# Half 0's query minimum and subtraction on GpSimd, and another order of bias rows, centring and root product in the layers

## The edit

GpSimd makes half 0's minimum and subtraction at the head of each layer, ahead of its roots; half 1's stays on VectorE. Half 0's first norm is centred after GpSimd's root product has been let go first, and scaled at once. TensorE lets the key bank's bias rows go at the exponential of the keys and the query bank's at the query sum, not both at the denominator; half 1's come ahead of the feed-forward's first chunk. A counter is merged with another to free a semaphore.

```diff
 # GpSimd
             def layer(l):
+                pool.wait_ge(S_["f_qe"], l * 2 + 1)
+                nc.gpsimd.tensor_scalar(z(0, 4), z(0, 4), 1.0, 1.0, ALU.min, ALU.subtract).then_inc(S_["f_ls"], 1)
                 if l > 0:
                     root(norm_count(l - 1, 1, 1) + 2, 1)
 # VectorE
-            def queries(h, s, less):
-                own.after(less)
-                return own.mark(V.scalar_tensor_tensor(z(h, 11), ps[h][:, 0, :], col(V_BQ, s), z(h, 4), ALU.add, ALU.max))
-
-            def denominator(h, summed, q_done):
-                own.after(max(summed, q_done))
+            def queries(l, h, s, less=None):
+                if less is None:
+                    dve.wait_ge(S_["f_ls"], l + 1)
+                else:
+                    own.after(less)
+                V.scalar_tensor_tensor(z(h, 11), ps[h][:, 0, :], col(V_BQ, s), z(h, 4), ALU.add, ALU.max
+                                       ).then_inc(S_["f_qd"], 1)
+
+            def denominator(l, h, summed):
+                dve.wait_ge(S_["f_qd"], l * 2 + (h + 1))
+                own.after(summed)
...
                 k_done = keys(l, 0)
-                less = queries_less(l, 0)
                 summed = key_sums(0, k_done)
-                denominator(0, summed, queries(0, s, less))
+                queries(l, 0, s)
+                denominator(l, 0, summed)
...
                 moments(0, own.n)
-                centred = centred_rows(l, 0, 0)
-                q_done = queries(1, s, queries_less(l, 1))
-                scale(l, 0, 0, centred)
-                denominator(1, key_sums(1, keys(l, 1)), q_done)
+                scale(l, 0, 0, centred_after_root(l, 0, 0))
+                queries(l, 1, s, queries_less(l, 1))
+                denominator(l, 1, key_sums(1, keys(l, 1)))
 # TensorE
             def biases(l, h, s):
-                pe.wait_ge(S_["f_den"], l * 2 + (h + 1))
+                pe.wait_ge(S_["f_ke"], l * 2 + (h + 1))
+                bias_rows(h, 2, 1, s)
+                pe.wait_ge(S_["f_qd"], l * 2 + (h + 1))
                 bias_rows(h, 0, 0, s, range(TILES // 2))
-                bias_rows(h, 2, 1, s)
...
                 turns(l, 0, 0)
+                biases(l, 1, s)
                 scaled(l, 0, 0)
-                for c in range(2):
+                for c in range(3):
                     ffn_in(l, 0, s, c)
-                biases(l, 1, s)
-                ffn_in(l, 0, s, 2)
                 attn_out(l, 1, s)
```

More of the change, by code:

```diff
@@ L302, in network @@
         names = """ld_rb p_rb p_pool p_own ld_const ld_ids ld_x ld_rows0 ld_rows ld_a1 ld_a ld_b ld_cat ld_d ld_gv ld_e ld_f0 ld_f1 ld_g ld_h st_out
-            dve k_mem p_mm p_mmc p_keyb p_hot
+            dve k_mem p_mm p_mmc p_hot
             p_gw
@@ L308, in network @@
             e_xl e_w e_hid e_hi e_lo e_acc e_accc e_accd e_gx e_p1 e_p1c e_p2 e_p2c e_sum e_g1 e_g1c e_g2 e_gw e_gl e_ge e_out
-            f_q f_k f_v f_ke f_qe f_ln f_den f_ratio f_u f_o f_og f_tr f_x f_y f_ft f_w1 f_h f_w2 f_w2g
+            f_q f_k f_v f_ke f_qe f_ln f_qd f_ls f_den f_ratio f_u f_o f_og f_tr f_x f_y f_ft f_w1 f_h f_w2 f_w2g
             g_res g_tr g_xf
@@ L663, in _ @@
             copy(batch_cols[:, :, :].rearrange("p a b -> p (a b)"), ps[0][:, 2, 0:3 * B], "p_mmc")
-            act.wait_ge(S_["p_keyb"], 1)
+            act.wait_ge(S_["p_hot"], 5)
             for h in HALVES:
@@ L994, in _ @@
             dve.wait_ge(S_["p_mmc"], PREP["rope"])
-            V.tensor_scalar(key_bias[:, :], vmask[:, 0:QUAD:HD], rope_bias[:, 1:2], None, ALU.mult).then_inc(S_["p_keyb"], 1)
+            V.tensor_scalar(key_bias[:, :], vmask[:, 0:QUAD:HD], rope_bias[:, 1:2], None, ALU.mult).then_inc(S_["p_hot"], 1)
             for h in HALVES:
@@ L1923, in leaf_output @@
                 if n == 0:
-                    pe.wait_ge(S_["p_hot"], 5)
+                    pe.wait_ge(S_["p_hot"], 6)
                 for h in HALVES:
```

## The program it belongs to

```python
fmap = lambda t: jax.nn.elu(t) + 1.0
for i in range(NUM_BLOCKS):            # 8
    residual = x
    Q = fmap(x @ Wq[i] + bq[i])
    K = fmap(x @ Wk[i] + bk[i])
    value = x @ Wv[i] + bv[i]
    KV = jnp.einsum('nsh,nsh->nh', K, value)
    Ksum = jnp.sum(K, axis=1)
    Z = 1.0 / (Q * Ksum[:, None, :] + EPS_ATTN)
    V = Q * KV[:, None, :] * Z
    attn_out = gelu(V @ Wo[i] + bo[i])
    x = _ln(attn_out + residual, ln1_s[i], ln1_b[i])
    residual = x
    h = gelu(x @ W1[i] + b1[i])
    ff_out = gelu(h @ W2[i] + b2[i])
    x = _ln(ff_out + residual, ln2_s[i], ln2_b[i])
```

## The kernel as it stood

| | |
|---|---|
| time, median of 3 runs | 631.35 us (630.35 to 632.39) |
| the profiled execution | 631.18 us, span 629.3 us |
| TensorE products busy | 572.5 us (91%) |
| VectorE busy | 432.4 us (69%) |
| ScalarE busy | 337.4 us (54%) |
| GpSimd busy | 118.7 us (19%) |
| chain that ended last | PE 72%, DVE 20%, ACT 4%, issue 4% |

### One profiled run, no edit

One profiled execution on the slowest core, in us unless ns is written; L12 is line 12 of the kernel. 1 busy time (PEld: TensorE's weight loads), 2 busy tenths in 40 slices (PEclk: granted clock), 3 DMA queues, 4 the chain that ended last, 5 costly groups with the idle time before them and its releaser, 6 DMA issues.

```text
span 629.3 us, 9476 instructions
## 1 busy us (share of the span) xinstructions
PE 572.5 (91%) x3262; PEld 409.3 (65%) x3276; DVE 432.4 (69%) x1041; ACT 337.4 (54%) x554; POOL 118.7 (19%) x98
## 2 busy tenths in 40 slices
PE   9677899999978989989897989899899998899997
PEld 4566677888854646555473746565477887477887
DVE  4899536577488677675758586676756577598954
ACT  4074234344435676565766575665744444298742
POOL 0320240232200120113111221111011663100000
PEclk9989999999999999999999999999999999799999
DMA  4123803630005001010101000010000000000001
GB/s 108 53 60 71 251 4 110 140 72 1 1 0 168 0 11 42 1 52 1 50 0 50 0 20 31 0 50 0 2 1 1 1 0 1 0 2 0 2 1 35
DMA packets 43995, 21.90 MB, mean 35 GB/s; under 512 B 14704, under 2 KB 41067, under 8 KB 43958
## 3 DMA queue, kind: packets, MB, share of 16 engines
q1 hardware_dynamic: 43958, 21.42, 12.9%
HBM read 20.82 MB, written 0.52 MB: 34 GB/s over the span
## 4 chain that ended last, share of the span: by engine, by line
PE 72%; DVE 20%; ACT 4%; issue 4%; POOL 0%; DVEq 0%; POOLq 0%
PE ps L1783 10%; PE ps L1703 9%; PE ps L1789 9%; PE ps L1685 9%; PE ps L1914 5%; PE ps L1940 4%; PE ps L1740 3%; PE ps L1761 3%; PE ps L1436 3%; PE ps L1947 2%; PE ps L1769 2%; ACT cf L641 2%; PE ps L1429 2%; DVE zr L1184 2%; PE ps L1599 1%
## 5 line engine op out<-in xcount | busy, mean ns | idle before, releaser
L736 ACT ACTIVATE zr<-ps 128x512 fp32r<-128x512 f32 x96 | 57.4, 598 | 81.3 <-PE ps L1685 77.8
L1184 DVE SCALAR_TENSOR_TENSOR zr<-ps,zr 128x512 fp32r<-128x512 f32 x96 | 64.6, 689 | 49.2 <-ACT zr L736 48.8
L541 POOL TENSOR_TENSOR rstd<-mv,minus_half 128x4 f32<-128x4 f32 x34 | 42.9, 1261 | 267.9 <-DVE mv L937 267.9
L1789 PEld LDWEIGHTS ps<-wl,z 128*128 128x128 f32 x512 | 64.1, 192 | 17.5 <-issue 9.6
L1783 PE MATMUL ps<-cf,wl 128*128 128x512 f32 x128 | 65.3, 612 | 6.9 <-ACT cf L641 6.9
L1789 PE MATMUL ps<-wl,z 128*128 128x128 f32 x512 | 68.4, 276 | 0.0
L808 ACT ACTIVATE z<-ps,vl 128x512 f32<-128x512 f32 x64 | 43.0, 687 | 25.8 <-PE ps L1783 25.7
L1703 PE MATMUL ps<-zr 128*128 128x512 f32 x144 | 47.5, 412 | 8.1 <-DVE zr L1184 7.8
L1436 PE MATMUL ps<-filler 128*128 128x512 bf16 x195 | 50.6, 398 | 1.8 <-POOL filler L530 0.9
L1740 PE MATMUL ps<-cf,wl 128*128 128x512 f32 x96 | 44.6, 600 | 6.1 <-ACT cf L641 6.1
L1685 PE MATMUL ps<-zr 128*128 128x512 f32 x144 | 45.6, 398 | 1.5 <-DVE zr L1112 1.5
(11 more groups left out here) (267 smaller groups left out, 1168.2 us busy)
## 6 DMA issues: line engine op xcount, KB each, us to landing
wl<-in_L_attn_W SPq DMA_DIRECT2D x16, 256.0 KB
big<-in_L_cond_weight SPq DMA_DIRECT2D x32, 64.0 KB, 1.8
arena<-in_L_cond_expert_wi SPq DMA_DIRECT2D x1, 1024.0 KB, 7.1
arena<-in_L_cond_expert_wo SPq DMA_DIRECT2D x4, 256.0 KB, 8.0
big<-in_L_ffn_q_w SPq DMA_DIRECT2D x2, 512.0 KB, 5.3
big<-in_L_ffn_k_w SPq DMA_DIRECT2D x2, 512.0 KB, 7.4
tree_v<-in_L_ffn_v_w SPq DMA_DIRECT2D x2, 512.0 KB, 6.9
arena<-in_L_cond_share_wi SPq DMA_DIRECT2D x1, 768.0 KB, 6.9
```

The lines of the kernel that those rows point to most:

```text
L541: nc.gpsimd.tensor_tensor(rstd[:, half, :], mv[:, half, :, 1], minus_half[:, :], ALU.pow).then_inc(S_["rstd"], 1)
L736: nc.scalar.activation(hidden_part(h, n, 0), ps[h][:, n % 2, :], ACT.Relu).then_inc(S_[k + "_hi"], 1)
L1184: V.scalar_tensor_tensor(hidden_part(h, n, 1), ps[h][:, n % 2, :], 0.0, hidden_part(h, n, 0), ALU.max, ALU.subtract).then_inc(S_[k + "_lo" ...
L1789: ins = T.matmul(ps[h][:, 2, tok(h, i)], z(h, c)[:, tok(h, i)], wl[s][:, 4 * D + FF + c * D:4 * D + FF + (c + 1) * D], start=False, stop=( ...
```

## On the chip

New time over old: 1.0083, so slower.

The changed kernel took 636.27 us (635.18 to 638.59, 7 runs) against 631.26 us (630.35 to 632.39, 7 runs) of the kernel before: a ratio of 1.0083, 95% interval 1.0069 to 1.0097. It is slower by 5.0 us, where 626.9 us and faster was forecast; the time lies outside the range. The profiled execution took 637.72 us, span 635.9.

A forecast was written before the change was run, and what follows sets the result against it. TensorE was taken to bound the layers (35.07 us each), except where half 0's attention waits for VectorE. The gains, 8 x (0.15 + 0.43) = 4.6 us, gave a forecast of 626.9 us, range 624.6 to 630.0 us.

The forecast's parts named there:

- the estimate of GpSimd's operation: Half 0's minimum and subtraction on GpSimd, 512 elements, one input: 0.5 to 1.4 us, likeliest 0.8; 0.15 us a layer won.
- The gain from VectorE: Between half 0's keys and their sums, VectorE loses the minimum and subtraction: at most 0.34 us a layer won.
- The way to the other side: GpSimd's operation runs like the two-tensor subtraction, stretched by VectorE's reads to 2.2 us: 636.7 us; chance of slower 0.09.
- The start of the operation: GpSimd can start once ScalarE's exponential has ended, at 225.78; VectorE will want the result at about 226.66.
- Half 1's bias rows: On TensorE's chain, moved ahead of the feed-forward's first chunk into a 0.79 us wait: 0.43 us a layer won.
- The earlier root and scaling of half 0: Half 0's root product and scaling come earlier: gains nothing itself, since fillers end after it.
- Half 0's earlier bias rows: On TensorE, in half 0's attention: they only move TensorE's idle time.

## Looking back

### Why the prediction was wrong

**The cause.** GpSimd needs 2.05 us for the minimum and subtraction of 128x512 numbers that VectorE makes in 0.42. VectorE reaches the query sum early and waits 1.10 us for it; from keys to query sum it is 2.50 us instead of 1.54, so 0.96 us are lost in each of eight layers, 7.7 us in all. With this operation alone put back on VectorE and everything else of the change kept, the kernel took 627.7 us (median; two of its five runs took 629.8 and 630.0), against 636.3 for the changed kernel and 631.1 for the kernel before. So the change is a loss of 7.5 us and a gain of 2.3 by the ratios of all runs, 8.6 and 3.4 by the medians.

**The step that failed: the estimate of GpSimd's operation.** The prediction put it at 0.5 to 1.4 us, likeliest 0.8, worked out from a copy of 1024 columns in 1.04 us and a difference of two tensors of 1024 columns in 2.73, with the one input as the reason to stay near the copy. The kernel before has no GpSimd operation of this form. Measured, the operation took 1.92 us with VectorE idle, 1.07 for half of the columns, and 1.49 with only the minimum. That is 3.3 ns a column, where the copy takes about 1.0 and the two-tensor difference 2.3 to 2.7: one input with two constants was dearer than two inputs. The term entered the sum as 0.15 us won a layer; it was 0.96 us lost.

The Trainium skill (GPSIMD Engine Reference, section Engine selection) says that elementwise work on GpSimd is about twice as slow as VectorE for two inputs and roughly at line rate for one. The copy at 0.61 us for 512 columns is nearer to that; the one-input operation here is not, at 4.9 times VectorE's 0.42 us, and the measurement decides.

**The gain from VectorE was overrated too.** The prediction took 0.34 us a layer as the most that leaving out the operation could win, as the next one starts 0.34 us behind it. But the key sums also wait for the keys to end: in the changed kernel they start 0.72 us behind the keys, in the kernel before 0.94, so 0.22 us is the most that a free operation could have won. This is small beside the 0.96 us lost.

**The sum has a slip.** 631.35 less 8 x 0.58 us is 626.7, and 626.9 was written. Nothing hangs on the 0.2 us.

**The way to the other side was named, with a time that came close, in part by luck.** The prediction gave 636.7 us in case the operation ran like the two-tensor difference and VectorE's simultaneous reads stretched it to 2.2 us. The length was nearly right. The stretching was not: with VectorE held idle the operation took 1.92 us, so VectorE adds 0.13 us in the median and 0.16 at most. The case put the query sum 1.1 us later where 0.96 was measured, some 1 us too much over eight layers, and it left out the 1 us that the rest of the change costs (below); the two cancel.

The Trainium skill (GPSIMD Engine Reference, section Key points) says that GpSimd shares its SBUF interfaces with VectorE and contends where VectorE has two SBUF inputs. The trace agrees in the seven layers in which the keys, with two inputs, ran 0.25 to 0.30 us into the operation and 0.11 to 0.16 us were added; where they ran 0.13 us into it, in the first layer, nothing was added.

The chance of a slower kernel was put at 0.09, although half of the 2.73 us of the two-tensor difference is 1.4 us, already longer than the 0.88 us that by its own working VectorE could spare.

**The start of the operation was right.** GpSimd began 0.09 us after ScalarE's exponential; VectorE was ready for the query sum 1.1 us after that exponential (231.31 - 1.10 - 229.12), where the prediction had 0.9.

**Half 1's bias rows were right, in kind and in size.** Moved ahead of the feed-forward's first chunk, into TensorE's wait for the affine step, they were to win 0.43 us a layer. In the changed kernel they run from 242.64 to 243.13 us, inside the wait that ends at 243.57. Putting them back in the kernel with all on VectorE cost 3.4 us by the ratios of all runs, 0.43 a layer (4.5 by the medians); in the traces it is 0.48 us in the layers behind the first (35.16 against 34.68) and nothing in the first. Besides the 0.43 us of the rows, the third chunk takes 0.86 us and not 1.06 when it follows the second directly, and about 0.1 us goes back to a new wait for half 1's weighted values.

**The earlier root and scaling of half 0 gained nothing, as said, but were not free.** With them, half 0's split bias rows and all on VectorE, but half 1's rows in the old place, the kernel took 632.2 us, against 631.1 for the kernel before beside it. Two things make up about this 1 us, and neither was in the prediction: the first layer is 0.8 us longer (34.99 against 34.21 us), with GpSimd's root of 1.02 us in its chain, and in the six layers behind it the denominator follows the query sum 0.1 us later.

**Half 0's earlier bias rows were to do no more than move TensorE's idle time.** With a late query sum they probably do more. In the kernel before, with only the operation moved to GpSimd, TensorE stood idle for 2.3 us ahead of the bias rows; in five of the seven layers behind the first the fillers then took 2.0 to 3.2 us and not 1.70, as the clock fell to its lower level for part of them (0.59 of full speed in one stretch of 2.7 us), and that kernel took 645.2 us, 6 more than the late sum alone explains. In the changed kernel, with these rows split, each idle time there is at or below 1.3 us, and its fillers took 1.70 us in all eight layers. No run moved these rows alone, so that they spare the changed kernel the loss is argued and not shown.

### What to carry to other kernels

An operation that goes to another engine is costed by a row of the same form on that engine; where the trace has none, a copy gives no more than a lower bound, and the forecast hangs on whether the longest plausible time still fits into the gap. VectorE was freed of an operation of 0.42 us and then waited 1.10: less busy time on an engine is worth nothing if the result it needs next comes later. A gap in which an engine waits for another (here 0.87 us ahead of the feed-forward) is the place for small independent work from the chain, and this was the part that paid.

### What the runs showed of the hardware that was not expected

- GpSimd's tensor-with-constants operation in float32 on 128x512: 1.49 us with one arithmetic step, 1.92 with two, 1.07 with two on 256 columns; a copy of 512 columns takes 0.61.
- That operation, begun while a two-tensor operation of VectorE was still running, took longer by the time that this one still ran, less 0.14 us: 0.13 us of overlap added nothing, 0.25 added 0.11, 0.28 added 0.14 and 0.30 added 0.16. A one-tensor sum beside the rest of it added nothing.
- GpSimd's power of 128x4 numbers took 1.77 us where VectorE's two-input centring started 0.03 us ahead of it (half 0's root in the kernel before), and 1.01 where the power started 0.15 us ahead (the changed kernel), though the centring ran beside it there too.
- After 2.3 us without work TensorE's seven fillers took 1.70 us in two of seven layers and 2.0 to 3.2 in the other five, with a granted clock of 0.59 in one such stretch; the same idle time did not always cost. After 1.3 us or less, in the changed kernel, they took 1.70 us each time.
